# Cross-attention of a decoder layer: the order of work on three engines, and where transposed probabilities are kept

## The chip, the cores and the metric

The kernel runs on one core of a Trainium2 chip. A core has five engines: PE (TensorE, matrix products and transposes), DVE (VectorE), ACT (ScalarE), POOL (GpSimd) and SP (SyncE, which issues the DMAs here). PE writes to PSUM, a memory of eight banks; DVE and ACT copy from there to SBUF. The metric is the device time of one execution in microseconds (us), the median of several runs.

## The reference

The reference is one decoder layer on x of 64 samples x 128 tokens x 256 columns, with a layer norm behind each part: self-attention (16 heads of 64), cross-attention to a context of the same shape (16 heads of 16), and a feed-forward part with weights and activations rounded to a 4-bit grid. Cross-attention, cut to what matters:

```python
q = rms_norm(heads(x @ Wq.T), q_norm_w)
k = rms_norm(heads(context @ Wk.T), k_norm_w)
v = heads(context @ Wv.T)
q, k = apply_rope(q, q_cos, q_sin), apply_rope(k, k_cos, k_sin)
attn = softmax(einsum('bhtd,bhsd->bhts', q, k) * 16 ** -0.5)
out = einsum('bhts,bhsd->bhtd', attn, v).reshape(B, T, C) @ Wo.T
x = layernorm(x + out)
```

## The kernel before, in words

Three functions run one after the other: self_attention (from line 76), cross_attention (from line 516), feed_forward. Each hands its result to the next through DRAM. Within a function every engine has its own list of instructions, and the order on each is written out by hand; semaphores (wait_ge, then_inc) tie the lists together. An engine that waits holds up everything behind it in its list.

Cross-attention handles one sample of 128 tokens at a time, 64 samples in 16 groups of four (GB). The first and the last group are written out, the ones between are a loop (every_group, line 26). In the body for sample n, work on several samples is mixed: the scores and the softmax of n, the weighing and the output of n-1, the turning of q and k of n+1, the projections of n+2, the input transposes of n+3.

PE, per sample (group, lines 721 to 748): scores(n), 16 matmuls into four banks s_bank, for 16 heads of 16 columns; project_qk(n+2); weigh(n-1), which has 32 matmuls with v (L707) and 16 with ones (L711), whose results are the row sums of the probabilities, both into o_bank; then four times transpose_probs(n, t), four transposes (L698) into the one bank t_bank, with other work between them: project_v(n+2), transpose_qk(n+1), project_out(n-1) and transpose_in(n+3), the last of which writes into o_bank. Before transposes t > 0, PE waits until the bank t-1 has been copied to pt in SBUF.

ACT (group, lines 811 to 830): exponent(n, t), four exponentials of one bank each (L798); copies of q and k (keep_qk), v (keep_v), turned q and k (keep_qkt, L789 and L791) and transposed x (keep_xt); keep_pt of banks 1 and 3 (L803); and in every second sample the layer norm of two samples (apply_norm, L808).

DVE (group, lines 912 to 931): negate_max(n), four reductions over s_bank (L877); finish_q(n+1) (L871), which waits for POOL's rms_ready and qk_added; sum_squares(n+2), a chain of square (L850), sum (L852), scale (L854) and the first guess of the inverse root (lines 49 and 51); normalise_o(n-1), the reciprocal of the sums (L886) and the product (L888); keep_pt of bank 0 (L882); turn(n+2) (L863); in every second sample the variance (lines 907 and 910); keep_pt of bank 2 (L882); add_residual(n-1) with its statistics (L896, L898).

POOL (group, lines 1001 to 1012): finish_k(n+1) (L980), turn_swapped(n+2) (L961), inverse_rms(n+2), which refines DVE's guess in 13 dependent instructions (refine_root, lines 64 to 70), add_turned(n+2) (L968), and in every second sample inverse_root, the inverse root of a layer norm (lines 990 to 999).

SP (group, lines 628 to 644) loads x and context four samples ahead, the residual rows, and stores pairs of finished samples.

Of the kernel before, what the change touches and what calls it, by code (L numbers as in the profile page):

```python
# [8 lines left out]
ACT = mybir.ActivationFunctionType  # L9
# [5 lines left out]
P = 128  # L15
GB = 4
# [499 lines left out]
def cross_attention(nc, x_dram, ctxt_dram, wqt_dram, wkt_dram, wvt_dram, wot_dram, q_norm_dram, k_norm_dram,  # L516
# [17 lines left out]
    with ExitStack() as ctx:  # L534
        def sb(name, shape, dt=F32):
            return ctx.enter_context(nc.sbuf_tensor("c_" + name, shape, dt))
# [22 lines left out]
        qt, kt = sb("qt", [P, KC, P]), sb("kt", [P, KC, 2, P])  # L559
        v = sb("v", [P, GB, HEADS, ROWS])  # L560
        probs = sb("probs", [P, TILES, 4, P])
        pt = sb("pt", [P, TILES, KC, 2, P])
        neg_max = sb("neg_max", [P, TILES, 4])
        rsum, ot = sb("rsum", [P, KC, P]), sb("ot", [P, KC, P])
        y = sb("y", [P, GB, D])
# [9 lines left out]
        masks_ready, rope_ready = sem("masks_ready"), sem("rope_ready")  # L575

        xt_done, qk_done, v_done, turned_done, s_done = sem("xt_done"), sem("qk_done"), sem("v_done"), sem("turned_done"), sem("s_done")
        t_done, pv_done, wo_done = sem("t_done"), sem("pv_done"), sem("wo_done")

        xt_ready, qk_kept, v_kept, qkt_ready = sem("xt_ready"), sem("qk_kept"), sem("v_kept"), sem("qkt_ready")  # L580
        probs_ready = sem("probs_ready")
        pt_ready = [sem("pt_ready_even"), sem("pt_ready_odd")]

        max_ready, sum_ready, ms_ready, qk_turned, qk_added, q_rotated = (
            sem(name) for name in ("max_ready", "sum_ready", "ms_ready", "qk_turned", "qk_added", "q_rotated"))
# [67 lines left out]
        def _(pe):  # L653
# [38 lines left out]
            def transpose_probs(n, t):  # L692

                if t > 0:
                    pe.wait_ge(pt_ready[(t - 1) % 2], 2 * n + (t - 1) // 2 + 1)
                pe.wait_ge(probs_ready, TILES * n + t + 1)
                for i in range(4):
                    last = nc.tensor.transpose(t_bank[:, i * P:(i + 1) * P], probs[:, t, i, :], ident[:, :])  # L698
                last.then_inc(t_done, 1)

            def weigh(n, b):
                for i in range(2):
                    pe.wait_ge(pt_ready[i], 2 * n + 2)
                for c in range(KC):
                    for w in range(2):
                        for t in range(TILES):
                            nc.tensor.matmul(o_bank[t * ROWS:(t + 1) * ROWS, c * P:(c + 1) * P], v[:, b, 8 * c + 2 * t + w, :],  # L707
                                             pt[:, t, c, w, :], start=w == 0, stop=w == 1)
                for w in range(2):
                    for t in range(TILES):  # L710
                        last = nc.tensor.matmul(o_bank[t * ROWS:(t + 1) * ROWS, D:2 * D].rearrange("p (c q) -> p c q", c=KC), ones[:, w, :],  # L711
                                                pt[:, t, :, w, :], start=w == 0, stop=w == 1)
                last.then_inc(pv_done, 1)

            def project_out(n):
# [5 lines left out]
            def group(g, first, last_group):  # L721
                for b in range(GB):
                    n = g * GB + b
                    head = first and b == 0
                    next1, next2, next3 = (not last_group or b + ahead < GB for ahead in (1, 2, 3))
                    scores(n)
                    if next2:
                        project_qk(n + 2, (b + 2) % GB, g + (b + 2) // GB)
                    if not head:
                        weigh(n - 1, (b - 1) % GB)  # L730
                    transpose_probs(n, 0)
                    if not head and not (first and b == 1):
                        pe.wait_ge(y_added, n - 1)
                    if next2:
                        project_v((b + 2) % GB)
                    transpose_probs(n, 1)
                    if next1:
                        if next2:
                            pe.wait_ge(qk_kept, n + 3)
                        transpose_qk(n + 1)  # L740
                    transpose_probs(n, 2)
                    if not head:
                        if next2:
                            pe.wait_ge(v_kept, n + 3)
                        project_out(n - 1)
                    if next3:
                        transpose_in(n + 3, (b + 3) % GB, g + (b + 3) // GB)
                    transpose_probs(n, 3)

            pe.wait_ge(const_loaded, 16)  # L750
# [11 lines left out]
            pe.wait_ge(masks_ready, 3)  # L762
            every_group(pe, G, group)
            weigh(B - 1, GB - 1)
            pe.wait_ge(y_added, B - 1)
            project_out(B - 1)

        @block.scalar
        def _(act):
# [28 lines left out]
                    last = nc.scalar.activation(probs[:, t, i, :], s_bank[t][:, i * P:(i + 1) * P], ACT.Exp, bias=neg_max[:, t, i:i + 1])  # L798
                last.then_inc(probs_ready, 1)

            def keep_pt(n, t):
                act.wait_ge(t_done, TILES * n + t + 1)
                nc.scalar.activation(pt[:, t, :, :, :].rearrange("p c w q -> p (c w q)"), t_bank[:, :], ACT.Copy).then_inc(pt_ready[1], 1)  # L803

            def apply_norm(m, j):
                act.wait_ge(rstd_ready, m + 1)
# [4 lines left out]
            def group(g, first, last_group):  # L811
                for b in range(GB):
                    n = g * GB + b
                    next1, next2, next3 = (not last_group or b + ahead < GB for ahead in (1, 2, 3))
                    exponent(n, 0)
                    if next2:
                        keep_qk(n + 2)
                    exponent(n, 1)
                    exponent(n, 2)
                    if next2:  # L820
                        keep_v(n + 2, (b + 2) % GB)
                    keep_pt(n, 1)
                    exponent(n, 3)
                    if next1:
                        keep_qkt(n + 1)
                    if next3:
                        keep_xt(n + 3)
                    if b % 2 == 0 and not first:
                        apply_norm(2 * g - 2 + b // 2, b // 2)
                    keep_pt(n, 3)  # L830

            for n in range(2):
                keep_xt(n)
# [10 lines left out]

        @block.vector
        def _(dve):
            def sum_squares(n):
                dve.wait_ge(qk_kept, n + 1)
                raw, sq = (x[:, :, :, :].rearrange("p i h d -> p (i h d)") for x in (qk_raw, qk_sq))
                nc.vector.tensor_tensor(sq, raw, raw, ALU.mult).then_inc(sum_ready, 1)  # L850
                dve.wait_ge(sum_ready, 4 * n + 1)
# [28 lines left out]
            def keep_pt(n, t):  # L880
                dve.wait_ge(t_done, TILES * n + t + 1)
                nc.vector.tensor_copy(pt[:, t, :, :, :].rearrange("p c w q -> p (c w q)"), t_bank[:, :]).then_inc(pt_ready[0], 1)  # L882

            def normalise_o(n):
                dve.wait_ge(pv_done, n + 1)
                nc.vector.reciprocal(rsum[:, :, :].rearrange("p c q -> p (c q)"), o_bank[:, D:2 * D]).then_inc(rsum_ready, 1)  # L886
# [25 lines left out]
            def group(g, first, last_group):  # L912
                for b in range(GB):
                    n = g * GB + b
                    head = first and b == 0
                    next1, next2 = (not last_group or b + ahead < GB for ahead in (1, 2))
                    negate_max(n)
                    if next1:
                        finish_q(n + 1)
                    if next2:  # L920
                        sum_squares(n + 2)
                    if not head:
                        normalise_o(n - 1)
                    keep_pt(n, 0)
                    if next2:
                        turn(n + 2)
                    if b % 2 == 1 and not (first and b == 1):
                        variance(2 * g - 1 + b // 2)
                    keep_pt(n, 2)
                    if not head:  # L930
                        add_residual(n - 1, (b - 1) % GB, g + (b - 1) // GB)

# [8 lines left out]
            last.then_inc(masks_ready, 1)  # L941
            dve.wait_ge(rope_ready, 3)
            for n in range(2):
                sum_squares(n)
                turn(n)
                if n == 0:
                    finish_q(0)
            every_group(dve, G, group)
            normalise_o(B - 1)
            add_residual(B - 1, GB - 1, G - 1)  # L950
            variance(2 * G - 1)
# [682 lines left out]
```

## Time and profile before

| | us |
|---|---|
| median of 3 runs (2788.53 to 2791.99) | 2790.19 |
| the profiled execution, its own time | 2791.05 |
| its span, first to last instruction | 2788.3 |

Busy time and share of the span, from the page: PE 2420.6 us (87%), PE's weight loads 1987.3 (71%), DVE 1838.0 (66%), ACT 1357.7 (49%), POOL 1208.7 (43%). These shares are averages over three stages of different kinds. A row of the trace gives the start of an instruction (or of several alike that follow each other, "x4"), its busy time, engine, line and operation, and the tiles it writes and reads; in brackets stands how long the engine was idle before it and whose result ended that. PE's matmuls overlap, so the time from one start to the next is often shorter than the busy time in the row.

### The profile page before, as it was taken

Reading aid. Unit: us, or ns where it says so; the run is one execution under the profiler, and the core shown is the slowest. Engines: PE = TensorE matmul, PEld = TensorE weight load, DVE = VectorE, ACT = ScalarE, POOL = GpSimd, SP = SyncE. Lnnn points to the kernel's source line nnn. Section 1 sums busy time; section 2 is a strip of 40 time slices with the busy share of each in tenths; the row PEclk is TensorE's granted clock in tenths of the full one; section 3 lists DMA queues with packets and bytes.
Section 4 is the critical chain, followed back from the end, with each engine's and each line's share of the span. In section 5 each row is a group of like instructions: output and inputs, shape, how many; then the busy total and the mean of one; then the engine's idle time right before and its main releaser. Section 6 shows DMA issues by size and latency. Waiting matters only on the chain. (4 is left out here: it accounts for less than half of the span.)

```text
span 2788.3 us, 55076 instructions
## 1 busy us (share of the span) xinstructions
PE 2420.6 (87%) x18850; PEld 1987.3 (71%) x18850; DVE 1838.0 (66%) x3427; ACT 1357.7 (49%) x4487; POOL 1208.7 (43%) x2292
## 2 busy tenths in 40 slices
PE   7999999999999999957787778778777399999997
PEld 6888888888888888735565556556555277777776
DVE  4555555555555555547767776776776688888886
ACT  4545554555455545435555555555555233343333
POOL 1223323332333233245555555555553256666665
PEclk9999999999999999978888888888888599999999
DMA  2000000000000000020111111111110111111111
GB/s 87 16 23 23 23 23 23 23 23 23 18 13 23 23 23 23 16 63 27 45 30 34 42 30 38 38 30 41 34 30 20 62 34 45 45 45 45 45 47 32
DMA packets 102112, 92.33 MB, mean 33 GB/s; under 512 B 6960, under 2 KB 101040, under 8 KB 102064
## 3 DMA queue, kind: packets, MB, share of 16 engines
q1 hardware_dynamic: 102064, 91.71, 10.6%
q8 instruction: 28, 0.46, 0.1%
q14 instruction: 20, 0.16, 0.0%
HBM read 66.52 MB, written 25.17 MB: 33 GB/s over the span
## 5 line engine op out<-in xcount | busy, mean ns | idle before, releaser
L501 POOL TENSOR_TENSOR a_probs<-a_probs,a_rsum 128x512 f32<-128x512 f32 x256 | 266.7, 1042 | 790.3 <-DVE a_rsum L398 790.3
L338 ACT ACTIVATE a_probs<-a_s_bank,a_neg_max 128x128 f32<-128x128 f32 x1024 | 360.3, 377 | 321.2 <-DVE a_neg_max L439 321.2
L698 PE MATMUL c_t_bank<-c_ident,c_probs 128*128 128x128 f32 x1024 | 222.5, 356 | 207.3 <-DVE c_pt L882 202.0
L698 PEld LDWEIGHTS c_t_bank<-c_ident,c_probs 128*128 128x128 f32 x1024 | 150.6, 180 | 279.4 <-issue 228.9
L439 DVE TENSOR_REDUCE a_neg_max<-a_s_bank 128x4 f32<-128x512 f32 x256 | 164.7, 685 | 269.0 <-PE a_s_bank L235 269.0
L798 ACT ACTIVATE c_probs<-c_s_bank,c_neg_max 128x128 f32<-128x128 f32 x1024 | 284.8, 382 | 64.9 <-DVE c_neg_max L877 64.9
L338 ACT ACTIVATION_READ_ACCUMULATOR a_probs<-a_s_bank,a_neg_max 128x1 f32 x1024 | 221.0, 216 | 0.0
L38 PE MATMUL a_ab_bank<-a_xt_hi,a_w_hi 128*128 128x512 f32 x512 | 216.7, 423 | 4.9 <-DVE a_w_lo L468 4.9
L877 DVE TENSOR_REDUCE c_neg_max<-c_s_bank 128x4 f32<-128x512 f32 x256 | 158.9, 683 | 73.5 <-PE c_s_bank L688 73.5
L40 PE MATMUL a_ab_bank<-a_xt_hi,a_w_lo 128*128 128x512 f32 x512 | 202.7, 396 | 0.0
L980 POOL TENSOR_TENSOR c_k_rot<-c_qk_cos,c_rms 128x256 f32<-128x256 f32 x64 | 57.5, 899 | 330.4 <-DVE c_q_rot L871 330.4
L39 PE MATMUL a_ab_bank<-a_xt_lo,a_w_hi 128*128 128x512 f32 x512 | 200.2, 391 | 0.0
L1273 PE MATMUL f_d_bank<-f_wd,f_ht 128*128 128x256 f32 (+1 forms) x768 | 193.9, 395 | 3.5 <-ACT f_ht L1324 3.5
L803 ACT ACTIVATE c_pt<-c_t_bank 128x512 f32<-128x512 f32 x128 | 76.0, 594 | 245.9 <-PE c_t_bank L698 244.7
L333 ACT ACTIVATE a_v<-a_ab_bank 128x512 f32<-128x512 f32 x128 | 76.6, 598 | 221.1 <-PE a_ab_bank L40 221.1
L882 DVE COPY c_pt<-c_t_bank 128x512 f32<-128x512 f32 x128 | 87.8, 686 | 135.8 <-PE c_t_bank L698 135.8
L1273 PEld LDWEIGHTS f_d_bank<-f_wd,f_ht 128*128 128x128 f32 (+1 forms) x768 | 138.5, 193 | 40.2 <-issue 25.8
L260 PE MATMUL a_y_bank<-a_wo_hi,a_ot_hi 128*128 128x256 f32 x512 | 155.9, 305 | 5.5 <-DVE a_y L407 4.1
L38 PE MATMUL f_gu_bank<-f_wgu,f_xt 128*128 128x512 f32 (+1 forms) x384 | 151.1, 393 | 9.7 <-DVE f_xt L1407 9.7
L38 PE MATMUL a_ab_bank<-a_w_hi,a_xt_hi 128*128 128x256 f32 x512 | 155.3, 303 | 4.0 <-DVE a_w_lo L468 4.0
L272 PE MATMUL a_t_bank<-a_ident,a_probs 128*128 128x128 f32 x1024 | 154.5, 273 | 3.9 <-POOL a_probs L501 3.1
L398 DVE RECIPROCAL a_rsum<-a_rsum 128x4 f32<-128x4 f32 x256 | 45.5, 178 | 167.3 <-ACT a_probs L338 167.3
(190 smaller groups left out, 6857.9 us busy)
## 6 DMA issues: line engine op xcount, KB each, us to landing
a_x_in<-in_x SPq DMA_DIRECT2D x16, 512.0 KB, 4.4
a_x_res<-in_x SPq DMA_DIRECT2D x16, 512.0 KB, 3.6
x<-a_y SPq DMA_DIRECT2D x16, 512.0 KB, 2.9
c_x_in<-x SPq DMA_DIRECT2D x64, 128.0 KB, 2.1
c_ctxt<-in_ctxt SPq DMA_DIRECT2D x64, 128.0 KB, 2.2
c_x_res<-x SPq DMA_DIRECT2D x64, 128.0 KB, 2.3
x<-c_y SPq DMA_DIRECT2D x32, 256.0 KB, 2.2
f_x_next<-x SPq DMA_DIRECT2D x16, 512.0 KB, 4.1
```

The source lines that it names most:

```text
L38: nc.tensor.matmul(out, stat[0], mov[0], start=start, stop=False)
L39: nc.tensor.matmul(out, stat[0], mov[1], start=False, stop=False)
L40: return nc.tensor.matmul(out, stat[1], mov[0], start=False, stop=stop)
L260: last = nc.tensor.matmul(dst, o[:, cols], m[:, pair, :], start=pair == 0 and b % 2 == 0 and i == 0, stop=pair == PAIRS - 1 and i == 2, sk ...
L272: last = nc.tensor.transpose(t_bank[:, b * P:(b + 1) * P], probs[:, s, b, :], ident[:, :])
L338: last = nc.scalar.activation(probs[:, s, b, :], s_bank[s][:, b * P:(b + 1) * P], ACT.Exp, bias=neg_max[:, s, b:b + 1], accum_out=rsum[:, ...
L439: nc.vector.tensor_reduce(neg_max[:, s, :], s_bank[s][:, :].rearrange("p (b n) -> p b n", b=GB), AX.X, ALU.max, negate=True).then_inc(max_ ...
L501: nc.gpsimd.tensor_tensor(probs[:, s, :, :], probs[:, s, :, :], rsum[:, s, :].unsqueeze(2).to_broadcast([P, GB, P]), ALU.mult).then_inc(no ...
L698: last = nc.tensor.transpose(t_bank[:, i * P:(i + 1) * P], probs[:, t, i, :], ident[:, :])
L798: last = nc.scalar.activation(probs[:, t, i, :], s_bank[t][:, i * P:(i + 1) * P], ACT.Exp, bias=neg_max[:, t, i:i + 1])
L877: nc.vector.tensor_reduce(neg_max[:, t, :], s_bank[t][:, :].rearrange("p (i k) -> p i k", i=4), AX.X, ALU.max, negate=True).then_inc(max_r ...
L1273: last = nc.tensor.matmul(d_bank[:, 0:D], ht[0:rows, c, :], wd[0:rows, c, :], start=c == 0, stop=c == FC - 1)
```

## The change

The diff touches cross_attention alone. Transposed probabilities, pt, are held twice, by the parity of the sample, and each of the four banks has a semaphore of its own (pt_ready). The matmuls for the row sums leave weigh and become add_sums, with its own semaphore sums_done, placed behind the first transposes; the reciprocal leaves normalise_o and becomes invert_sums. The copy of bank 2 goes from DVE to ACT, so that ACT copies banks 1, 2 and 3. On DVE the copy of bank 0 stands right behind finish_q, and sum_squares is split: square behind that copy, mean_square behind normalise_o. On PE project_v, the second and third transposes and transpose_qk change places, and transpose_in goes ahead of project_out, with a wait for ot_ready of the sample before (it overwrites the bank that normalise_o reads). On ACT the layer norm goes to the end of the sample's list.

```diff
-        pt = sb("pt", [P, TILES, KC, 2, P])
+        pt = sb("pt", [P, 2, TILES, KC, 2, P])
...
-        pt_ready = [sem("pt_ready_even"), sem("pt_ready_odd")]
+        pt_ready = [sem(f"pt_ready{t}") for t in range(TILES)]
...
                 if t > 0:
-                    pe.wait_ge(pt_ready[(t - 1) % 2], 2 * n + (t - 1) // 2 + 1)
+                    pe.wait_ge(pt_ready[t - 1], n + 1)
...
+            def add_sums(n, b):
+                for w in range(2):
+                    for t in range(TILES):
+                        last = nc.tensor.matmul(o_bank[t * ROWS:(t + 1) * ROWS, D:2 * D].rearrange("p (c q) -> p c q", c=KC), ones[:, w, :],
+                                                pt[:, b % 2, t, :, w, :], start=w == 0, stop=w == 1)
+                last.then_inc(sums_done, 1)
+
             def weigh(n, b):
-                for i in range(2):
-                    pe.wait_ge(pt_ready[i], 2 * n + 2)
+                for t in range(TILES):
+                    pe.wait_ge(pt_ready[t], n + 1)
...
-                for w in range(2):
-                    for t in range(TILES):
-                        last = nc.tensor.matmul(o_bank[t * ROWS:(t + 1) * ROWS, D:2 * D].rearrange("p (c q) -> p c q", c=KC), ones[:, w, :],
-                                                pt[:, t, :, w, :], start=w == 0, stop=w == 1)
...
                     transpose_probs(n, 0)
+                    if not head:
+                        add_sums(n - 1, (b - 1) % GB)
+                    transpose_probs(n, 1)
                     if not head and not (first and b == 1):
                         pe.wait_ge(y_added, n - 1)
                     if next2:
                         project_v((b + 2) % GB)
-                    transpose_probs(n, 1)
+                    transpose_probs(n, 2)
                     if next1:
                         if next2:
                             pe.wait_ge(qk_kept, n + 3)
                         transpose_qk(n + 1)
-                    transpose_probs(n, 2)
+                    if next3:
+                        if not head:
+                            pe.wait_ge(ot_ready, n)
+                        transpose_in(n + 3, (b + 3) % GB, g + (b + 3) // GB)
                     if not head:
                         if next2:
                             pe.wait_ge(v_kept, n + 3)
                         project_out(n - 1)
-                    if next3:
-                        transpose_in(n + 3, (b + 3) % GB, g + (b + 3) // GB)
                     transpose_probs(n, 3)
...
-            def keep_pt(n, t):
+            def keep_pt(n, b, t):
                 act.wait_ge(t_done, TILES * n + t + 1)
-                nc.scalar.activation(pt[:, t, :, :, :].rearrange("p c w q -> p (c w q)"), t_bank[:, :], ACT.Copy).then_inc(pt_ready[1], 1)
+                nc.scalar.activation(pt[:, b % 2, t, :, :, :].rearrange("p c w q -> p (c w q)"), t_bank[:, :], ACT.Copy).then_inc(pt_ready[t], 1)
...
                     exponent(n, 2)
+                    keep_pt(n, b, 1)
+                    exponent(n, 3)
                     if next2:
                         keep_v(n + 2, (b + 2) % GB)
-                    keep_pt(n, 1)
-                    exponent(n, 3)
+                    keep_pt(n, b, 2)
                     if next1:
                         keep_qkt(n + 1)
                     if next3:
                         keep_xt(n + 3)
+                    keep_pt(n, b, 3)
                     if b % 2 == 0 and not first:
                         apply_norm(2 * g - 2 + b // 2, b // 2)
-                    keep_pt(n, 3)
...
+            def invert_sums(n):
+                dve.wait_ge(sums_done, n + 1)
+                nc.vector.reciprocal(rsum[:, :, :].rearrange("p c q -> p (c q)"), o_bank[:, D:2 * D]).then_inc(rsum_ready, 1)
...
                     negate_max(n)
                     if next1:
                         finish_q(n + 1)
+                    keep_pt(n, b, 0)
                     if next2:
-                        sum_squares(n + 2)
+                        square(n + 2)
                     if not head:
+                        invert_sums(n - 1)
                         normalise_o(n - 1)
-                    keep_pt(n, 0)
                     if next2:
+                        mean_square(n + 2)
                         turn(n + 2)
                     if b % 2 == 1 and not (first and b == 1):
                         variance(2 * g - 1 + b // 2)
-                    keep_pt(n, 2)
                     if not head:
                         add_residual(n - 1, (b - 1) % GB, g + (b - 1) // GB)
```

## Rows read from the trace of the kernel before

**Rows 1.** The page's 40 slices of the span: TensorE's granted clock in tenths

```profile
PEclk9999999999999999978888888888888599999999
```

**Rows 2.** Line 871 over the whole trace: ns min/median/max, first and last start (us)

```profile
L871 DVE TENSOR_TENSOR c_q_rot<-c_qk_cos,c_rms x64: 411/414/426, 1217.6 to 2140.3; 128x256 f32<-128x256 f32 x64
```

**Rows 3.** Windows of one sample: length, busy PE PEld DVE ACT POOL, clock, DMA share, GB/s

```profile
1353.20:1359.60 6.40, 6.40 (x81) 4.52 (x80) 5.42 (x10) 5.32 (x17) 2.20 (x3) 1.00 0.44 123
1359.60:1362.80 3.20, 0.02 (x1) 0.03 (x1) 3.13 (x6) 0.38 (x1) 2.28 (x10) 0.90 0.31 82
1362.80:1367.50 4.70, 4.70 (x18) 3.93 (x19) 1.62 (x5) 2.63 (x8) 4.12 (x11) 0.50 0.00 0
```

**Rows 4.** List of waits, samples 2 to 60: us in total, times, longest

```profile
PE c_t_bank L698 <- DVE c_pt L882: 183.8, 58, 3.2
```

**Rows 5.** Timeline of DVE in one sample: start us, busy us

```profile
1342.52 0.41 DVE L871 TENSOR_TENSOR c_q_rot<-c_qk_cos,c_rms 128x256 f32<-128x256 f32 x1
1342.85 0.68 DVE L850 TENSOR_TENSOR c_qk_sq<-c_qk_raw 128x512 f32<-128x512 f32 x1
1343.57 0.69 DVE L852 TENSOR_REDUCE c_ms<-c_qk_sq 128x32 f32<-128x512 f32 x1
...
1345.54 1.75 DVE L886 RECIPROCAL c_rsum<-c_o_bank 128x256 f32<-128x256 f32 x1
...
1347.67 0.68 DVE L882 COPY c_pt<-c_t_bank 128x512 f32<-128x512 f32 x1
1348.26 0.74 DVE L863 TENSOR_TENSOR c_qk_cos<-c_qk_raw,c_rope_w 128x512 f32<-128x512 f32 x1
```

**Rows 6.** Timeline of PE in two samples

```profile
1353.20 1.15 PE L688 MATMUL c_s_bank<-c_kt,c_qt 32*128 32x256 f32 x16
...
1357.10 1.05 PE L711 MATMUL c_o_bank<-c_pt,c_ones 128*32 128x256 f32 x16
1358.07 0.66 PE L698 MATMUL c_t_bank<-c_ident,c_probs 128*128 128x128 f32 x4
1358.57 1.03 PE L671 MATMUL c_v_bank<-c_wkv,c_ctxt 128*128 128x256 f32 x4
1362.78 1.11 PE L698 MATMUL c_t_bank<-c_ident,c_probs 128*128 128x128 f32 x4 [3.18 <-DVE c_pt L882]
...
1396.82 0.38 PE L657 MATMUL c_o_bank<-c_ident,c_x_in 128*128 128x128 f32 x2
1397.04 0.60 PE L698 MATMUL c_t_bank<-c_ident,c_probs 128*128 128x128 f32 x4
...
1397.57 1.15 PE L688 MATMUL c_s_bank<-c_kt,c_qt 32*128 32x256 f32 x16
```

**Rows 7.** Timeline of DVE and POOL ahead of the first sample

```profile
1220.67 0.68 DVE L863 TENSOR_TENSOR c_qk_cos<-c_qk_raw,c_rope_w 128x512 f32<-128x512 f32 x1
...
1220.83 0.62 POOL L64 TENSOR_TENSOR c_rms_h<-c_ms,c_consts 128x32 f32<-128x32 f32 x1 [0.33 <-DVE c_rms L51]
...
1223.88 2.48 DVE L877 TENSOR_REDUCE c_neg_max<-c_s_bank 128x4 f32<-128x512 f32 x4 [2.53 <-PE c_s_bank L688]
...
1224.68 0.25 POOL L69 TENSOR_TENSOR c_rms_t<-c_rms_t,c_consts 128x32 f32<-128x32 f32 x1
...
1225.22 1.27 POOL L968 TENSOR_TENSOR c_qk_cos<-c_qk_cos,c_qk_sin 128x512 f32<-128x512 f32 x1
...
1226.53 0.43 DVE L871 TENSOR_TENSOR c_q_rot<-c_qk_cos,c_rms 128x256 f32<-128x256 f32 x1 [0.17 <-POOL c_qk_cos L968]
```

**Rows 8.** Timeline of ACT in one sample

```profile
1363.92 0.60 ACT L803 ACTIVATE c_pt<-c_t_bank 128x512 f32<-128x512 f32 x1 [3.91 <-PE c_t_bank L698]
1364.42 1.14 ACT L798 ACTIVATE c_probs<-c_s_bank,c_neg_max 128x128 f32<-128x128 f32 x4
...
1365.68 0.88 ACT L791 ACTIVATE c_kt<-c_qk_bank,c_head_mask 128x256 f32<-128x256 f32 x2
```

**Rows 9.** Timeline of PE in the last sample

```profile
2154.47 1.08 PE L698 MATMUL c_t_bank<-c_ident,c_probs 128*128 128x128 f32 x4 [2.73 <-DVE c_pt L882]
```

More of the change, by code:

```diff
@@ L577, in cross_attention @@
         xt_done, qk_done, v_done, turned_done, s_done = sem("xt_done"), sem("qk_done"), sem("v_done"), sem("turned_done"), sem("s_done")
-        t_done, pv_done, wo_done = sem("t_done"), sem("pv_done"), sem("wo_done")
+        t_done, sums_done, pv_done, wo_done = sem("t_done"), sem("sums_done"), sem("pv_done"), sem("wo_done")
         xt_ready, qk_kept, v_kept, qkt_ready = sem("xt_ready"), sem("qk_kept"), sem("v_kept"), sem("qkt_ready")
         probs_ready = sem("probs_ready")
-        pt_ready = [sem("pt_ready_even"), sem("pt_ready_odd")]
+        pt_ready = [sem(f"pt_ready{t}") for t in range(TILES)]
         max_ready, sum_ready, ms_ready, qk_turned, qk_added, q_rotated = (
@@ L706, in weigh @@
                         for t in range(TILES):
-                            nc.tensor.matmul(o_bank[t * ROWS:(t + 1) * ROWS, c * P:(c + 1) * P], v[:, b, 8 * c + 2 * t + w, :],
-                                             pt[:, t, c, w, :], start=w == 0, stop=w == 1)
-                for w in range(2):
-                    for t in range(TILES):
-                        last = nc.tensor.matmul(o_bank[t * ROWS:(t + 1) * ROWS, D:2 * D].rearrange("p (c q) -> p c q", c=KC), ones[:, w, :],
-                                                pt[:, t, :, w, :], start=w == 0, stop=w == 1)
+                            last = nc.tensor.matmul(o_bank[t * ROWS:(t + 1) * ROWS, c * P:(c + 1) * P], v[:, b, 8 * c + 2 * t + w, :],
+                                                    pt[:, b % 2, t, c, w, :], start=w == 0, stop=w == 1)
                 last.then_inc(pv_done, 1)
@@ L764, in _ @@
             weigh(B - 1, GB - 1)
+            add_sums(B - 1, GB - 1)
             pe.wait_ge(y_added, B - 1)
@@ L846, in _, with square @@
         def _(dve):
-            def sum_squares(n):
+            def square(n):
                 dve.wait_ge(qk_kept, n + 1)
@@ L850, in sum_squares, with mean_square @@
                 nc.vector.tensor_tensor(sq, raw, raw, ALU.mult).then_inc(sum_ready, 1)
+            def mean_square(n):
                 dve.wait_ge(sum_ready, 4 * n + 1)
@@ L878, in negate_max, with keep_pt @@
                                             AX.X, ALU.max, negate=True).then_inc(max_ready, 1)
-            def keep_pt(n, t):
+            def keep_pt(n, b, t):
                 dve.wait_ge(t_done, TILES * n + t + 1)
-                nc.vector.tensor_copy(pt[:, t, :, :, :].rearrange("p c w q -> p (c w q)"), t_bank[:, :]).then_inc(pt_ready[0], 1)
+                nc.vector.tensor_copy(pt[:, b % 2, t, :, :, :].rearrange("p c w q -> p (c w q)"), t_bank[:, :]).then_inc(pt_ready[t], 1)
+            def invert_sums(n):
+                dve.wait_ge(sums_done, n + 1)
+                nc.vector.reciprocal(rsum[:, :, :].rearrange("p c q -> p (c q)"), o_bank[:, D:2 * D]).then_inc(rsum_ready, 1)
             def normalise_o(n):
                 dve.wait_ge(pv_done, n + 1)
-                nc.vector.reciprocal(rsum[:, :, :].rearrange("p c q -> p (c q)"), o_bank[:, D:2 * D]).then_inc(rsum_ready, 1)
                 dve.wait_ge(rsum_ready, n + 1)
@@ L943, in _ @@
             for n in range(2):
-                sum_squares(n)
+                square(n)
+                mean_square(n)
                 turn(n)
@@ L948, in _ @@
             every_group(dve, G, group)
+            invert_sums(B - 1)
             normalise_o(B - 1)
```

## The prediction

> **What bounds the kernel now.** I read the slices of the page first: TensorE's granted clock is full up to the seventeenth slice and falls short of full for the next twelve [rows 1]. The starts of the DVE line 871, one per sample, place these slices: they run from 1217.6 to 2140.3 us, 64 of them [rows 2], so this stretch is cross-attention, the only stage that the diff touches. From sample 1 (1226.5 us, in [rows 7]) to sample 63 it takes 913.8 us, 14.74 per sample.
>
> Then the busy time inside one 14.30 us sample, in three pieces [rows 3]. In the first 6.4 us PE never stops. In the next 3.2 us PE does nothing and DVE works all the time. In the last 4.7 us PE works all the time at a granted clock of 0.50, that is 1.2 GHz. No engine is full: of 14.30 us PE has 11.12, DVE 10.17, ACT 8.34, POOL 8.60. So the limit is an order, and the list of waits names it: PE waits 183.8 us in 58 samples for a copy by DVE of transposed probabilities [rows 4]. The DVE timeline shows why [rows 5]: that copy, L882, starts 5.15 us after L871 (1342.52 to 1347.67), because squares, mean squares, reciprocal and normalisation stand ahead of it. The transposes that it copies were done long before: they start at 1358.07, and the next ones at 1362.78, after 3.18 us of waiting [rows 6].
>
> **The change, edit by edit.** Zero is F, the start of L871 in a sample.
>
> *DVE's order.* Copy 0 now stands right behind L871. It needs the first transposes, which PE does before the sums. DVE then runs, with start-to-start times from [rows 5]: L871 0.33; copy 0.59; square 0.60 (taken as the copy's, since nothing waits for it at once); reciprocal and normalisation 2.13; then mean square and the first guess of the root, L852 to the next instruction, 1.97. The sum is 5.62, and the rotation L863 starts there. Residual, statistics and maxima follow. Copy 2 (0.68) leaves DVE.
>
> *What mean_square being late does.* This is the step that I expect to set the new period. Its result goes to POOL, which refines the root in 13 short instructions and adds the rotated halves (L968); the next sample's L871 waits for that. The trace shows this chain unhidden once, before the first sample [rows 7]: L863 starts at 1220.67, POOL's L968 at 1225.22 takes 1.27, L871 starts at 1226.53. That is 5.86 us. So F to F is a ring over DVE and POOL: 5.62 + 5.86 = 11.48 us. In the kernel before the same ring is shorter, as mean square stands right behind the square, and it hides in 14.74.
>
> On POOL, L980 and L961 (and, in odd samples, the inverse root) lie between F and 5.6 and are off the ring; POOL is busy 8.60 us of a sample [rows 3].
>
> *The rows and a rule on ports.* POOL's L64 took 0.62 beside DVE's L863, where its neighbours take 0.25, and L69 took 0.25 beside the maxima L877 [rows 7]. So only the rotation slows the ring, and the 5.86 has that in it. The Trainium skill (SBUF — State Buffer, Who interferes with whom) says that a DVE instruction with two SBUF inputs and a GpSimd instruction that reads SBUF exclude each other, and that a reduction doesn't take part; the trace agrees (0.62 against 0.25). By that rule the square, with two SBUF inputs too, could also hold POOL, but off the ring.
>
> *PE's order.* At full clock scores, projections, weighing and sums take 4.87 (1353.20 to 1358.07), of which the sums 0.97; four transposes 0.50 (to 1358.57) [rows 6]. Now the first transposes start at 3.90 and the sums end at 5.37 after the scores begin. From the second transposes on: transposes 0.50, V projection 0.97 (taken as the sums'), transposes 0.50, four transposes of q and k 0.50, output projection 0.97 (four matmuls as for V), input transposes and last transposes 0.75 (1396.82 to 1397.57) [rows 6]: 4.19. Together 9.56 us, no work removed. The second transposes start at F + 1.13 (0.33, copy 0.68, 0.12 to pass on, as 1347.67 + 0.68 to the start after it), and with waits the next scores at F + 5.6.
>
> *New waits on PE.* The third transposes now wait for ACT's copy of bank 1: with the drain (0.15), 0.60 for the copy [rows 8] and 0.12 it returns beside the V projection, and costs about nothing. The last ones wait for ACT's copy of bank 2, which stands behind an exponent group of 1.14 [rows 8] and keep_v; it ends near F + 4.4, under the q/k transposes and the output projection. Without that cover each would cost about 0.75. The input transposes wait for ot_ready (F + 3.8) with the output projection behind them, which needed it anyway; PE gets there at F + 3.6, so 0.2.
>
> *ACT* takes one more copy, 0.60: 8.34 becomes 8.9 of 11.48. Its copy, then the three q/k copies (about 1.15 with L791's 0.88 [rows 8]) end near F + 5.5, when the scores need them. The norm goes behind copy 3; the next exponents are due at F + 7.8, and it ends by F + 7.6. The store on SP's queue starts some 0.6 later, with most of a sample to spare. SP's loads keep their place, three samples ahead of their use. No DMA is added.
>
> *Two banks of transposed probabilities* cost no time: they let copy 0 of a sample be written before the sums of the last one have read theirs.
>
> *Other rings.* Scores at F + 5.6, maxima behind DVE's residual work at F + 7.2 (7.7 in odd samples), 2.48 long [rows 7]: DVE is ready for the next L871 at F + 9.6 or 10.1. POOL is ready at 11.48. So DVE would wait for POOL about 1.4 to 1.9 us, and PE about 1.6 between the sums' end (F + 11.0) and the second transposes (F + 12.6).
>
> *The clock.* Each fall in [rows 3] follows 3.2 us of idle PE. With half of that I take the clock to stay at 2.4 GHz in this stage. If it doesn't, 1.9 us of slack on DVE absorb part. The Trainium skill (TensorE: Matmul & The Clock Gate, The HAM clock gate) says that the default is the halved clock and that activity releases it; [rows 3] agree, and shorter idle should then mean fewer falls.
>
> **The sum.** Sample 1 to 2 takes about 12.0 (the head is hardly changed), then 61 × 11.48 = 700.3: 712 against 913.8, so 202 saved. In the last two samples the wait of about 2.7 us ([rows 9] shows the last) shrinks too, though nothing bounds them but PE and copies: 2 each, 4 in all. 2791.05 (the profiled execution, span 2788.3) − 206 = 2585. That execution stands 0.9 above the median of 2790.19, which I neglect. Bounds for the unseen: the ring cannot be shorter than 11.4 unless POOL is faster than in [rows 7], so 2578, and some us more if the head and the tail gain more: 2570. If each of the two copy round trips stays uncovered for half its price, the slack still hides it.
>
> **Rivals.** *A, the clock goes on falling.* For: 1.6 us of idle per sample are left. Against: only 3.2 us falls are shown. If the 4.19 us of PE work were all at half clock, scores start at F + 9.2 (V projection no longer covers anything) and the next L871 at F + 12.9; with half of that work slow, at about 12.2. That is 61 × 0.7 = 43 to 61 × 1.4 = 86 more: 2628 to 2671. Chance 0.12.
>
> *B, ACT becomes the bound.* Copies 1 and 2, exponents and q/k copies form one queue, and a late link there delays the scores. Slack on the DVE side is 1.4 to 1.9, so it needs more than two uncovered round trips (0.75 each) to show; with three, a period of about 12.3: 2635. Chance 0.06.
>
> *C, PE is the bound* and the POOL ring doesn't bind: then the period is the loop through scores, first transposes and copy 0, 5.6 + 3.90 + 0.66 + 0.05 − 0.33 = 9.9, so 61 × 1.6 = 98 less: 2487. The Trainium skill (Perfetto Trace Analysis, Identifying the Most-Contended Engine) would have it so, since it takes the engine with the highest occupancy as the bottleneck, which is PE and not POOL. Against it stands the wait of L871 for L968, seen in [rows 7]. Chance 0.03.
>
> *D, slower.* One mechanism: POOL's 13 short root instructions, now beside other DVE work, each stall as L64 did (0.62 instead of 0.25). 13 × 0.37 = 4.8 more on the ring gives 16.3 per sample, 61 × 1.6 = 95 over before: 2885. It decides from 3.3 us on (14.74 − 11.48), nine instructions stalled. Against: 0.25 beside L877. Chance 0.03.
>
> *E, no change*: another wait takes all of the 3.2 us, say input transposes waiting for a late ot_ready. The order above leaves that little room. Chance 0.02.
>
> **Numbers.** The forecast has 0.74. The range reaches from 2570 to 2640, which holds the forecast, B and the milder half of A, 0.8 to 0.85 in all. A measurement of this kernel tells about 0.2% (5.6 us) from no change. Faster by more than that: forecast, A, B, C, 0.95; within it 0.02; slower 0.03.
>
> **What would show it.** In the profile after: L871 every 11.5 us, with a wait for POOL's L968 of 1.3 to 1.9 us before it; the wait of PE for copy 0 down from 3.2 to about 1.6 per sample; the granted clock near full in the slices of cross-attention; ACT's copies at three per sample; PE's waits for ACT's copies under 0.3 us each. Wrong if L871 does not wait for L968, or if the clock rows still show 0.50 in every sample, or if POOL's short instructions are near 0.6.

## The result, and the profile after

The changed kernel takes 2563.05 us (median of 4 runs, 2560.46 to 2565.41) against 2790.99 us before: the ratio is 0.9184, with a 95% interval of 0.917 to 0.9199. The forecast was 2585 us, in a range of 2570 to 2640. So the sign and nine tenths of the gain were right (206 of 228 us), but the result lies 7 us below the range. The profiled execution took 2563.16 us, with a span of 2561.4.

The profile of the changed kernel, first the clock line of its page:

```profile
PEclk9999999999999999997999999999996999999999
```

Where [rows 1] had a long row of eights, cross-attention now runs at full clock; the two dips lie ahead of its first rotation and behind its last (1153 to 1217 and 1985 to 2049 us), and between 1250 and 1900 us the granted clock is 1.00. The rotation of q (L882 in the new numbering, L871 in [rows 2]) over the whole trace:

```profile
L882 DVE TENSOR_TENSOR c_q_rot<-c_qk_cos,c_rms x64: 416/425/427, 1216.0 to 1916.4; 128x256 f32<-128x256 f32 x64
its engine sat idle before it (us, times) until:
  POOL c_qk_cos L985: 99.4, 63
```

From first to last 700.4 us, where it was 922.7. In 63 of 64 samples DVE waited for POOL's sum of the rotated halves (L985, L968 before). The list of waits over 58 samples (1250 to 1900 us; total us, times, longest):

```profile
DVE c_q_rot L882 <- POOL c_qk_cos L985: 89.1, 58, 1.7
...
PE c_t_bank L698 <- DVE c_pt L893: 44.6, 58, 0.9
...
PE c_qk_bank L680 <- POOL c_k_rot L997: 21.2, 29, 0.9
```

PE's wait for copy 0 (bank 0 of the transposed probabilities) fell from 183.8 us in 58 samples [rows 4] to 44.6, that is to 0.8 us a sample, where about 1.6 were expected. DVE's wait for POOL, 1.5 us a sample, is now the one that ends last. DVE's timeline of two samples and the middle of a third, to be read against [rows 5]:

```profile
1403.08 0.43 DVE L882 TENSOR_TENSOR c_q_rot<-c_qk_cos,c_rms 128x256 f32<-128x256 f32 x1 [1.45 <-POOL c_qk_cos L985]
1403.42 0.68 DVE L893 COPY c_pt<-c_t_bank 128x512 f32<-128x512 f32 x1
1404.02 0.68 DVE L859 TENSOR_TENSOR c_qk_sq<-c_qk_raw 128x512 f32<-128x512 f32 x1
1404.62 1.75 DVE L897 RECIPROCAL c_rsum<-c_o_bank 128x256 f32<-128x256 f32 x1
...
1406.82 0.68 DVE L863 TENSOR_REDUCE c_ms<-c_qk_sq 128x32 f32<-128x512 f32 x1
1407.53 0.27 DVE L865 TENSOR_SCALAR c_ms<-c_ms 128x32 f32<-128x32 f32 x1
1407.83 0.64 DVE L49 TENSOR_SCALAR c_rms<-c_ms 128x32 int32<-128x32 int32 x1
...
1408.60 0.68 DVE L874 TENSOR_TENSOR c_qk_cos<-c_qk_raw,c_rope_w 128x512 f32<-128x512 f32 x1
...
1414.48 0.42 DVE L882 TENSOR_TENSOR c_q_rot<-c_qk_cos,c_rms 128x256 f32<-128x256 f32 x1 [1.49 <-POOL c_qk_cos L985]
...
1418.36 0.67 DVE L863 TENSOR_REDUCE c_ms<-c_qk_sq 128x32 f32<-128x512 f32 x1
1419.06 0.18 DVE L865 TENSOR_SCALAR c_ms<-c_ms 128x32 f32<-128x32 f32 x1
1419.28 0.18 DVE L49 TENSOR_SCALAR c_rms<-c_ms 128x32 int32<-128x32 int32 x1
...
1419.59 0.69 DVE L874 TENSOR_TENSOR c_qk_cos<-c_qk_raw,c_rope_w 128x512 f32<-128x512 f32 x1
...
1425.46 0.43 DVE L882 TENSOR_TENSOR c_q_rot<-c_qk_cos,c_rms 128x256 f32<-128x256 f32 x1 [1.46 <-POOL c_qk_cos L985]
...
1429.20 0.68 DVE L863 TENSOR_REDUCE c_ms<-c_qk_sq 128x32 f32<-128x512 f32 x1
1429.91 0.58 DVE L865 TENSOR_SCALAR c_ms<-c_ms 128x32 f32<-128x32 f32 x1
1430.53 0.18 DVE L49 TENSOR_SCALAR c_rms<-c_ms 128x32 int32<-128x32 int32 x1
...
1430.84 0.69 DVE L874 TENSOR_TENSOR c_qk_cos<-c_qk_raw,c_rope_w 128x512 f32<-128x512 f32 x1
...
1436.72 0.42 DVE L882 TENSOR_TENSOR c_q_rot<-c_qk_cos,c_rms 128x256 f32<-128x256 f32 x1 [1.70 <-POOL c_qk_cos L985]
```

The order is the one foretold. The second half of the ring, from the rotation L874 to the next L882, takes 5.88, 5.87 and 5.88 us; 5.86 were expected. The first half takes 5.52, 5.11 and 5.38 us; 5.62 were expected. 5.11 comes back in every second sample, with 5.52 and 5.38 by turns between, so the mean is 5.28. The difference lies in two short instructions: L865 and L49 took 0.45 and 0.65 us in nearly every sample before (L854 and L49 then, between the rows of [rows 5]). Now both take 0.18 in every second sample, and one or both are longer in the others.

### The profile page after: what moved, and what is told of

It is laid out like the page before. It is cut to its first block and busy times, and to the rows that moved or that the text cites. A ratio compares the mean times of both kernels' runs of the same rounds, so it can differ in the third digit from the quotient of the medians.

```text
span 2561.4 us, 55110 instructions
## 1 busy us (share of the span) xinstructions
PE 2312.1 (90%) x18850; PEld 1883.4 (74%) x18850; DVE 1757.0 (69%) x3363; ACT 1381.7 (54%) x4551; POOL 1228.4 (48%) x2292
## 5 line engine op out<-in xcount | busy, mean ns | idle before, releaser
L698 PE MATMUL c_t_bank<-c_ident,c_probs 128*128 128x128 f32 x1024 | 164.3, 283 | 52.9 <-DVE c_pt L893 47.8
L698 PEld LDWEIGHTS c_t_bank<-c_ident,c_probs 128*128 128x128 f32 x1024 | 113.1, 141 | 121.0 <-ACT c_probs L806 72.4
L811 ACT ACTIVATE c_pt<-c_t_bank 128x512 f32<-128x512 f32 x192 | 117.4, 611 | 98.2 <-PE c_t_bank L698 94.2
L1100 POOL TENSOR_TENSOR f_hq<-f_qh_q,f_sh 128x704 f32<-128x704 f32 x64 | 102.7, 1604 | 109.9 <-DVE f_qh_q L1095 109.9
L1080 ACT ACTIVATE f_qh_m<-f_qh_w 128x704 f32<-128x704 f32 x64 | 50.7, 793 | 187.4 <-POOL f_qh_w L1073 187.4
```

## The experiments

Each is compared with the kernel before, run on the same chip. The first ones undo or isolate one part; the later ones go on from the changed kernel. Differences from the changed kernel are taken from its 2563.05 us, measured on another occasion; the kernel before took 2788.5 to 2791.0 us on these occasions.

**e1: only copy 0 moved.**

```diff
                         finish_q(n + 1)
+                    keep_pt(n, 0)
                     if next2:
                         sum_squares(n + 2)
                     if not head:
                         normalise_o(n - 1)
-                    keep_pt(n, 0)
```

> The kernel before with one edit: on DVE the copy of bank 0 stands right behind L871, ahead of the squares. If the late copy alone held the kernel, the sample loses the whole 3.2 us wait: 11.5 us a sample, about 2590 us in all. My theory: the wait moves. Copy 0 then ends near 6.3 us after the scores begin, but reciprocal and normalisation end near 11.0, the output projection waits for them behind the third transposes, and copy 2 on DVE comes later still, so the next scores start at 13.3 to 14.0: about 2700 to 2750 us, with a wait of 2 to 3 us of PE for c_ot in every sample.

Measured: 2707.16 us, ratio 0.9704 (0.9688 to 0.972), 13.65 us a sample. The waits over the samples between 1250 and 1900 us name what took over:

```profile
PE c_v_bank L718 <- DVE c_ot L888: 98.2, 48, 2.2
```

PE now waits 2.0 us a sample for the normalised output, as expected. The earlier copy alone is worth a third of the gain; the other edits move what is late next.

**e2: POOL's turn_swapped behind inverse_rms, in the kernel before.**

```diff
-                        turn_swapped(n + 2)
                         inverse_rms(n + 2)
+                        turn_swapped(n + 2)
                         add_turned(n + 2)
```

> The kernel before with POOL's turn_swapped (L961) moved behind inverse_rms, so that it no longer runs beside DVE's L854 and L49. Theory ports: these two take 0.45 and 0.65 us because POOL reads SBUF at that time; they fall to about 0.18 each, copy 0 comes 0.7 us earlier, and a sample takes 0.7 less: about 2747 us. Rival, the durations belong to the instructions: 0.45 and 0.65 stay, and the time stays within 5 us of 2791.

Measured: 2715.09 us, ratio 0.9732 (0.9715 to 0.9748). The groups of these two DVE lines, first of the kernel before (1236 to 2094 us), then of e2 (1236 to 1900 us); behind the count stand busy us and mean ns:

```profile
L49 DVE TENSOR_SCALAR c_rms<-c_ms 128x32 int32<-128x32 int32 x58 | 36.9, 637 | 2.0
L854 DVE TENSOR_SCALAR c_ms<-c_ms 128x32 f32<-128x32 f32 x58 | 26.1, 449 | 2.0
```

```profile
L49 DVE TENSOR_SCALAR c_rms<-c_ms 128x32 int32<-128x32 int32 x49 | 8.9, 182 | 1.7
L854 DVE TENSOR_SCALAR c_ms<-c_ms 128x32 f32<-128x32 f32 x49 | 8.9, 181 | 1.7
```

This settles the durations: 0.64 and 0.45 us were mostly waiting beside POOL's turn_swapped, and with that moved they are 0.18 each. The saving, 74 us, is larger than the 43 expected: 0.73 us a sample comes from the two instructions, which is what PE's wait for copy 0 loses too (3.2 to 2.5 us). Almost every sample takes 13.65 us, where before one in three took 15.6 and the others 14.3 to 14.5. Where the rest, about 0.4 us a sample, comes from was not tried separately; the granted clock between 1250 and 1850 us is 0.87 instead of 0.85.

**e3 and e5: PE kept busy while it waits, in the kernel before.** Added matmuls write a bank that is free at that time; nothing reads their results.

```diff
                         project_v((b + 2) % GB)
+                        pe.wait_ge(qk_kept, n + 3)
+                        for i in range(6):
+                            nc.tensor.matmul(qk_bank[:, 0:D], wq[:, i % 2, 0:P], wkv[:, i % 2, 0:D],
+                                             start=i % 2 == 0, stop=i % 2 == 1)
```

e3 had 12 in place of 6.

> The kernel before with 12 more matmuls of 128x256 per sample on PE, behind project_v, into a bank that nothing uses at that moment; their results are not used. They fill about 2.9 of the 3.2 us in which PE waits for copy 0. If the half clock behind the idle time costs what the rows suggest (the stretch from the second transposes to the next scores takes 4.7 to 5.9 us where full clock needs about 3.7), a sample falls from 14.74 to about 13.3: about 2700 us, with the granted clock at 1.00. If the half clock is hidden behind other waits: 2791, or a little more.

Measured: 2793.9 us, ratio 1.0025 (1.0015 to 1.0035). This missed its aim: the 12 matmuls took 5.34 us instead of 2.9 (each shows as two records of the trace), ran past copy 0 and held PE back. The stretch behind them, up to the next scores, was short (3.5 us), so e5 asks the same with 6:

> As e3 with 6 added matmuls where e3 had 12. In e3 they took 5.3 us and held the second transposes back until 11.4 us after the scores began (9.6 before), while the stretch from there to the next scores fell to 3.5 us at a clock of 1.00. Six take 2.7 us and end before copy 0. If the half clock costs what that says, a sample takes 9.6 + 3.5 = 13.1: about 2690 us. If it is hidden: 2791.

Measured: 2684.21 us, ratio 0.962 (0.9604 to 0.9636). PE's timeline of one sample:

```profile
1403.63 1.15 PE L688 MATMUL c_s_bank<-c_kt,c_qt 32*128 32x256 f32 x16
...
1409.86 2.75 PE L738 MATMUL c_qk_bank<-c_wkv,c_wq 128*128 128x256 f32 x12
1413.21 0.65 PE L698 MATMUL c_t_bank<-c_ident,c_probs 128*128 128x128 f32 x4 [0.60 <-DVE c_pt L885]
```

PE still waits for copy 0 until 9.58 us after the scores begin, as in [rows 6], but the rest then runs at full clock and every sample takes 13.10 us. More work on PE made the kernel 105 us faster. The granted clock between 1250 and 1850 us is 1.00, where it was 0.85. So the half clock behind the idle time of [rows 3] cost the kernel before about 105 us, a little under half of what the change gains.

**e4: row sums back behind weigh, one set of transposed probabilities.**

```diff
-        pt = sb("pt", [P, 2, TILES, KC, 2, P])
+        pt = sb("pt", [P, 1, TILES, KC, 2, P])
...
                         weigh(n - 1, (b - 1) % GB)
+                        add_sums(n - 1, (b - 1) % GB)
                     transpose_probs(n, 0)
-                    if not head:
-                        add_sums(n - 1, (b - 1) % GB)
```

> The kernel after with the row sums put back directly behind weigh, ahead of the first transposes, and transposed probabilities held once. Theory ring: the period is set by L882 to L882 over DVE and POOL; the first transposes end 0.97 us later, near 5.5 us after the scores begin, and copy 0 starts at 5.5 us now, so nothing is lost: 2563, within 8 us. If the place of the sums is what freed PE, a sample grows by up to 1 us: up to 2624 us.

Measured: 2563.14 us, the time of the changed kernel. As long as L882 waits for POOL, the place of the sums and the second set are worth nothing.

**e6: mean_square directly behind square**, in the changed kernel (the two lines of DVE's list change places with the reciprocal and the normalisation).

> The kernel after with mean_square directly behind the square. Theory ring: POOL starts 2 us earlier and L882's wait for POOL's sum disappears, but reciprocal and normalisation come 2 us later, the output projection waits for them, and the next scores start at 7.7 us after L882 where they start at 5.8 to 6.2 now: 11.4 us a sample, about 2578 us, with PE waiting about 2 us a sample for c_ot. If the POOL ring alone held the kernel: 10 us a sample, about 2490.

Measured: 2601.94 us, ratio 0.9326 (0.931 to 0.9341). The wait of L882 for POOL is gone, PE waits up to 2.1 us for c_ot, and three samples in four take 11.35 to 11.45 us, as expected. The fourth takes 13.46 most times, which was not. Three stretches of such a sample (length, busy PE, PEld, DVE, ACT, POOL, then granted clock, DMA share and GB/s):

```profile
1412.00:1414.27 2.27, 0.23 (x4) 0.01 (x1) 2.17 (x4) 1.80 (x6) 1.70 (x8) 1.00 0.00 0
1414.27:1417.28 3.01, 3.01 (x10) 2.22 (x10) 1.25 (x3) 0.38 (x1) 2.62 (x7) 0.54 0.00 0
1417.28:1420.00 2.72, 2.72 (x23) 2.16 (x23) 1.36 (x4) 2.06 (x5) 0.50 (x1) 0.89 0.00 0
```

After 2.0 us of waiting PE worked on at a granted clock near one half. In the other three samples it waits 1.57 to 1.68 us and works on at 1.00. Behind two of the waits of 2.0 us (those that end at 1320.55 and 1845.41) the clock stayed at 1.00 too, and the samples took 11.85 and 11.82 us.

**e7: finish_q behind copy 0 and square**, in the changed kernel.

```diff
-                    if next1:
-                        finish_q(n + 1)
                     keep_pt(n, b, 0)
                     if next2:
                         square(n + 2)
+                    if next1:
+                        finish_q(n + 1)
```

> The kernel after with L882 (finish_q) behind copy 0 and the square, so that these two leave the ring over DVE and POOL and no longer wait for POOL. Theory ring: the ring falls to about 9.7 us; what binds then is the loop of scores, first transposes, copy 0 (10.1) in one sample, and in the other, where POOL's inverse root stands ahead of k's rotation, the wait of the turned q and k (up to 11.6): a mean of 10.2 to 10.9, 2505 to 2545 us. If PE or ACT bound the kernel after: 2563.

Measured: 2529.62 us, ratio 0.906 (0.9042 to 0.9077), 33 us below the changed kernel. L882's wait for POOL falls to one of 0.8 us between 1250 and 1900 us. Samples take 10.25 to 10.6 us, now and then 11.0, and one in four 11.4; in every second sample PE waits for the rotated k:

```profile
PE c_qk_bank L680 <- POOL c_k_rot L997: 40.2, 30, 1.9
```

**e8: copy 2 back on DVE**, behind rotation and variance, in the changed kernel.

> The kernel after with the copy of bank 2 back on DVE, behind the rotation and the variance. Theory ring: copy 2 ends near 7 us after L882 where ACT ends it before 5, the last transposes and the next scores start 1.3 to 1.7 us later, which uses up DVE's slack of 1.3 to 1.5 us: 11.2 to 11.5 us a sample, 2565 to 2585 us. If the third copy on ACT is what frees the kernel: 12 us a sample and more, over 2610.

Measured: 2608.02 us, ratio 0.9358 (0.9335 to 0.938): 45 us more than the changed kernel. Most samples take 11.6 to 11.8 us, 0.1 to 0.3 over the end of what was expected, and now and then one takes 12.0 to 13.2, with the clock at 0.50 for 3 us behind PE's wait of 1.5 us for copy 2 (a row of PE, then the window behind the wait, in columns as in e6):

```profile
1382.42 1.11 PE L698 MATMUL c_t_bank<-c_ident,c_probs 128*128 128x128 f32 x4 [1.52 <-DVE c_pt L892]
```

```profile
1382.42:1385.48 3.06, 3.06 (x20) 1.93 (x20) 0.63 (x2) 0.60 (x1) 2.43 (x10) 0.50 0.00 0
```

A wait of the same 1.52 us that ends at 1335.69 leaves the clock at 1.00, and that sample takes 11.78. The expectation left the clock out. That ACT makes this copy is worth 45 us: some 32 of them in the common samples (11.68 against 11.16, 62 times), the rest in the long ones.

**e9: POOL's inverse root of the layer norm between turn_swapped and inverse_rms**, in the changed kernel, so that turn_swapped is over when DVE's two short instructions come.

```diff
                         turn_swapped(n + 2)
+                    if b % 2 == 0 and not first:
+                        inverse_root(2 * g - 2 + b // 2)
+                    if next2:
                         inverse_rms(n + 2)
                         add_turned(n + 2)
-                    if b % 2 == 1 and not (first and b == 1):
-                        inverse_root(2 * g - 1 + b // 2)
...
             every_group(pool, G, group)
+            inverse_root(2 * G - 2)
```

> The kernel after with POOL's inverse root of a layer norm moved from the end of the odd samples into the even ones, between turn_swapped (L978) and inverse_rms. L978 then ends before DVE's L865 and L49 begin in every sample. Theory ports: the two fall from 0.27 and 0.64 us to about 0.2 in the samples where they are long now, PE's wait of 0.9 us for the rotated k goes, and both kinds of sample take 10.9 to 11.1 us: 2550 to 2558 us. If the long samples have another cause: 2563.

Measured: 2554.68 us, ratio 0.9162 (0.9148 to 0.9175). The same two groups, of the changed kernel and of e9 (1250 to 1900 us):

```profile
L865 DVE TENSOR_SCALAR c_ms<-c_ms 128x32 f32<-128x32 f32 x59 | 18.6, 315 | 2.0
L49 DVE TENSOR_SCALAR c_rms<-c_ms 128x32 int32<-128x32 int32 x59 | 16.8, 284 | 2.0
```

```profile
L49 DVE TENSOR_SCALAR c_rms<-c_ms 128x32 int32<-128x32 int32 x59 | 10.8, 182 | 2.0
L865 DVE TENSOR_SCALAR c_ms<-c_ms 128x32 f32<-128x32 f32 x59 | 10.7, 182 | 2.0
```

With 0.18 us in every sample, samples take 10.98 and 11.16 us in turn, 11.07 on average instead of 11.16. The longer ones have the inverse root in their ring: from L874 to the next L882 they take 6.01 us instead of 5.87. The time falls by 8 us, by the ratios to the kernel before 6, with intervals that overlap; in the traces, first to last rotation takes 695.1 us instead of 700.4, and the rest lies outside.

**e10: four more POOL instructions at the head of inverse_rms**, in the changed kernel, with results that nothing reads.

```diff
                 pool.wait_ge(ms_ready, n + 1)
+                for i in range(4):
+                    nc.gpsimd.tensor_tensor(spare[:, i, :], ms[:, :], consts[:, 0, :], ALU.mult)
```

> The kernel after with four more POOL instructions of the size of L64 per sample, at the head of inverse_rms, into a tensor that nothing reads. They start 0.21 to 0.25 us apart. Theory ring: they lengthen the ring by 0.85 to 1.0 us and every sample by the same: 2615 to 2625 us, and up to 2645 if the longer idle time of PE (0.9 now, 1.8 then) lets the clock fall. If PE or DVE bound the kernel after: 2563, since DVE waits 1.5 us a sample for POOL.

Measured: 2613.41 us, ratio 0.9374 (0.9356 to 0.9392): 50 us more than the changed kernel, 0.8 a sample, and 1.6 below the range expected.

```profile
DVE c_q_rot L883 <- POOL c_qk_cos L986: 128.3, 54, 2.6
...
PE c_t_bank L699 <- DVE c_pt L894: 88.9, 55, 1.7
```

L883 (the same rotation) waits 2.4 us where it waited 1.5: what POOL adds is passed on whole. The granted clock stays at 1.00, though PE waits up to 1.7 us for copy 0.

**e11 and e12: e7 with the inverse root moved.** e11 puts e9's edit on e7.

> e7 (finish_q behind copy 0 and square) with the edit of e9 added. The rotated k no longer comes 1.6 us late in every second sample, but POOL's inverse root now stands in the ring of the other: 10.2 to 11.0 us a sample, 2505 to 2535 us against 2530 of e7. A ring of 9.7 us in every sample would give 2475.

Measured: 2538.12 us, ratio 0.9104 (0.9088 to 0.912): samples of 10.25 to 10.32 and 11.32 in turn, slower than e7 alone and 3 us above the range expected. PE still waits up to 0.7 us for the rotated k in every second sample. e12 cuts the root in two:

```diff
+            def finish_root(m):
+                base = m * ROOT_STEPS
                 after(base + 4, nc.gpsimd.tensor_tensor(var_t[:, :], var_t[:, :], consts[:, 1, 0:2], ALU.add))
...
                         turn_swapped(n + 2)
+                    if b % 2 == 0 and not first:
+                        finish_root(2 * g - 2 + b // 2)
+                    if next2:
                         inverse_rms(n + 2)
```

> e7 (finish_q behind copy 0 and square) with POOL's inverse root of a layer norm cut in two: its first four instructions stay at the end of the odd samples, the other five go into the even samples between turn_swapped and inverse_rms. In e7 the long sample (11.4 us) waits for the rotated k behind the whole root, in e11 for the root in the ring; the short one takes 10.25 in both. Theory ring: half the root in each leaves 0.5 us of the wait in one and 0.2 in the other: 10.3 to 10.6 us a sample, 2505 to 2525 us, faster than e7. If POOL's place for the root is not the cause of the long sample: 2530.

Measured: 2519.87 us, ratio 0.9038 (0.9026 to 0.905), 43 us below the changed kernel and the fastest of all. Samples take 10.25 to 10.4, and one in four 10.9.

## Why the prediction was right in its mechanism and wrong in its number

**The bound and what replaces it: right.** Copy 0 was late, its wait fell, and the new limit is the ring over DVE and POOL. L882 waits for L985 in 63 samples, for 1.45 to 1.7 us (1.4 to 1.9 expected). e10 lengthens the ring and the time follows; e7 shortens it and the time falls until the next limit; e4 changes PE's order without touching it and nothing happens.

**The step that failed is the term "mean square and the first guess of the root, L852 to the next instruction, 1.97".** It was taken from a row of before as if the duration belonged to the instructions. They measured 1.78 (1406.82 to 1408.60), 1.23 (1418.36 to 1419.59) and 1.64 (1429.20 to 1430.84), and 1.47 on average, 0.50 less. Other spacings were slightly longer, reciprocal to mean square 2.20 instead of 2.13 and square to reciprocal up to 0.74 instead of 0.60. So the first half of the ring was 5.28 us on average instead of 5.62, and 61 samples took 680.9 us (1235.5 to 1916.4), 11.16 each, where 700.3 were expected: 19 of the 22 us by which the forecast was off. The first interval took 10.7 us instead of 12.0, and the remaining 1 us or so lies outside these intervals.

The prediction read the contention between DVE and POOL in one direction only, L64 slowed by the rotation [rows 7], and took DVE's side as fixed. e2 shows the other direction: 0.45 and 0.64 us beside POOL's turn_swapped, 0.18 without. The rows that [rows 5] leaves out, with POOL's at that time, already had it:

```profile
1344.29 0.45 DVE L854 TENSOR_SCALAR c_ms<-c_ms 128x32 f32<-128x32 f32 x1
1344.77 0.65 DVE L49 TENSOR_SCALAR c_rms<-c_ms 128x32 int32<-128x32 int32 x1
1345.45 0.18 DVE L51 TENSOR_SCALAR c_rms<-c_rms 128x32 int32<-128x32 int32 x1
```

```profile
1343.98 1.40 POOL L961 TENSOR_TENSOR c_qk_sin<-c_qk_raw,c_rope_w 128x256 f32<-128x256 f32 x2
```

L51, of the same shape, took 0.18 once POOL was done, and L49 ended (1345.42) with the second of POOL's two instructions (1345.38). The Trainium skill (SBUF — State Buffer, Who interferes with whom) names tensor_scalar among the operations that can, in a mode that uses two ports, take the port pair that DVE shares with GpSimd, and says that whoever issues first holds it for the whole instruction. The trace agrees as far as the ends of L49 and of POOL's pair go, and e2's 0.18 against 0.64; whether DVE was in that mode no run here shows. In the changed kernel mean square comes later. POOL's timeline there:

```profile
1407.03 1.41 POOL L978 TENSOR_TENSOR c_qk_sin<-c_qk_raw,c_rope_w 128x256 f32<-128x256 f32 x2
...
1415.65 1.86 POOL L978 TENSOR_TENSOR c_qk_sin<-c_qk_raw,c_rope_w 128x256 f32<-128x256 f32 x2
```

The first of these runs beside L865 and L49 (1407.53 and 1407.83), since the inverse root stands ahead of it on POOL; the second is over at 1417.5, well ahead of them (1419.06). e9 takes the overlap away, and both instructions take 0.18 in every sample.

**The range failed with it.** Its lower end rested on "the ring cannot be shorter than 11.4 unless POOL is faster"; DVE's half was the one that could be faster, and that half had no lower bound.

**The clock: right, in part by luck, and larger than the text showed.** The forecast had it full because 1.6 us of idle PE is half of 3.2. e5 prices it at 105 us in the kernel before. Rival A (falls go on) didn't come about in the changed kernel: between 1250 and 1900 us PE's longest wait for a result is 0.9 us, less than forecast. With waits of 1.5 us the clock could have fallen, as e8 shows, though it need not have (e10). Rival A's own start of the scores, F + 9.2, does not come out of its terms (1.13 + 2 × 4.19 = 9.5), and in [rows 1] fifteen slices, not twelve, fall short of full; the sum rests on neither.

**Copy round trips and ACT: right.** L882 has 1.5 us of slack and no wait for ACT's copies shows. e8 shows what that edit is worth. One thing was not seen: in every second sample PE waits 0.9 us for the rotated k, behind POOL's inverse root.

```profile
1407.22 0.41 PE L680 MATMUL c_qk_bank<-c_ident,c_q_rot 128*128 128x128 f32 x2 [0.92 <-POOL c_k_rot L997]
```

The slack hid it there; in e7 it becomes the limit, and e12, which moves half the root, takes 10 us off e7.

**The place of the sums and the second set of transposed probabilities: costed at nothing, right** (e4).

**Rivals B to E:** ACT or PE as the bound and a full replacement of the wait are excluded by the waits shown and by e10. Of POOL's root instructions only the first is slow (L64, 0.63 us, beside the rotation L874); the others take 0.23 to 0.26 us, so rival D is excluded too.

## What to carry to other kernels

Take an instruction's duration from a row only together with what ran beside it on another engine, bound it from below by the shortest row of the same shape, and ask whether the change keeps that neighbour. After a wait is removed, look for the ring that program order alone makes (a rotation that waits, ahead of a copy that need not); moving the waiting instruction behind the others was worth 33 us here (e7). Before reordering a kernel whose matrix engine stalls at a regular place, price its clock with useless matmuls in the gap.

## What the runs showed of the hardware that was not expected

Added matmuls alone made the kernel 105 us faster (e5). Falls of the clock do not follow the length of one wait: waits of up to 1.7 us in every sample left it at 1.00 (e10), waits of 1.5 us lowered it now and then (e8), and waits of 2.0 us, which come in one sample of four, most times (e6). What else decides was not tried. Two 32-column VectorE instructions took 0.45 and 0.64 us beside GpSimd's turn_swapped (kernel before) and 0.18 us without it (e2).
